# Expert results scattered home slot by slot, and layer 1's context values projected behind the last slot

### What does this kernel compute?

```python
def _moe(x, rw, rb, w1, b1, w2, b2):
    xf = x.reshape(T, D)
    router_weights = softmax(xf @ rw + rb, axis=-1)
    topw, topi = top_k(router_weights, K)                  # K = 2
    topw = softmax(topw, axis=-1)
    combine = zeros((T, E)).at[arange(T)[:, None], topi].add(topw)
    h = gelu(einsum('td,edf->etf', xf, w1) + b1[:, None, :])
    eo = einsum('etf,efd->etd', h, w2) + b2[:, None, :]
    return einsum('etd,te->td', eo, combine)

def _mha(x, ctx, wq, wk, wv, wo):                          # layer 1
    v = (ctx @ wv).reshape(b, t, N_HEADS, HEAD_SIZE)
    ...
```

### What was edited?

The results no longer go to a table by slot. GpSimd also scatters the number of each pair (`token_id`, four bytes) into a table `ids` by the same `place_no`; the sync queue loads a slot's numbers into `slot_id`, and GpSimd scatters each finished slot (two DMAs of 128 rows) straight to the pair's row in `returned`. Unused rows of a slot carry numbers past the end, filled in ahead. After the last slot the sync queue loads the results with four plain DMAs of 512 KB, two for each half of the tokens. A slot's rows lie across partitions as `(p t)` instead of `(t p)`. The four value projections of layer 1's cross attention move from ahead of that attention to behind the last slot's products; ScalarE instead of VectorE copies them out, into the place of the context (`ctxT`), which nothing reads afterwards.

```diff
@@ -283,7 +283,6 @@
         steps += stack_steps("ca1", "k", u)
     for u in range(B):
         steps += split_steps("ca1", "q", u)
-    steps += [("v", "ca1", u) for u in range(B * SE // S)]
     steps += parts["C"][2] + [("mlp", "ca1"), ("out",)]
     return steps, parts
 
@@ -392,6 +391,8 @@
         slot_ef = sb("slot_ef", [1, SLOTS])
         slot_e = sb("slot_e", [1, SLOTS], U32)
 
+        no_token = lg[0:SLOTS * SLOT // (NT * E), :, :].rearrange("p t e -> p (t e)").bitcast(U32)
+
         def table(n, *shape, at=[0]):
             view = vx[:, at[0]:at[0] + n]
             at[0] += n
@@ -410,6 +411,8 @@
         ends = table(4 * (4 + E), 4, 4 + E)
         place = table(NT * E, NT, E)
         past = table(SLOTS * E, SLOTS, E)[0:1]
+        token_id = table(TOP * NT, TOP, NT).bitcast(U32)
+        slot_id = table(SLOTS * ST, SLOTS, ST).bitcast(U32)
         b2 = table(D, D)[0:E]
         combT = otok[0:E, :, :].rearrange("e t d -> e (t d)")
 
@@ -492,13 +495,17 @@
             return b * a.KT + kt
 
         def v_head(a, tile, h):
+            if a.name == "ca1":
+                at = tile * P + h % 2 * 64
+                return ctxT[:, h // 2, at:at + 64]
             if a.layer:
                 return vx[:, tile * D + h * 64:tile * D + h * 64 + 64]
             return vx[:, tile * 272 + h * 17:tile * 272 + h * 17 + 32]
 
 
         sent = nc.dram_tensor("sent", (SLOTS * SLOT, D), F32, kind="Internal").ap()
-        computed = nc.dram_tensor("computed", (SLOTS * SLOT, D), F32, kind="Internal").ap()
+        returned = nc.dram_tensor("returned", (TOP * T + SLOTS * SLOT, D), F32, kind="Internal").ap()
+        ids = nc.dram_tensor("ids", (SLOTS * SLOT, 1), U32, kind="Internal").ap()
         def bias_columns_of(att, which="kq"):
 
             return [(biasT[att + x][HALF * e:HALF * e + HALF, c:c + 1],
@@ -552,7 +559,9 @@
         b1_load = [signal(f"b1_load{i}") for i in range(2)]
         slot_in = [signal(f"slot_in{i}") for i in range(2)]
         slot_out = [signal(f"slot_out{i}") for i in range(2)]
-        back_in = [signal(f"back_in{t}") for t in range(NT)]
+        back_in = [signal(f"back_in{b}") for b in range(B)]
+        ids_out = signal("ids_out")
+        ids_in = [signal(f"ids_in{i}") for i in range(2)]
 
         a_keys, b_keys = [], []
         a_turn = {} if known is None else known["_a_turn"]
@@ -561,6 +570,9 @@
         def a_slot(key):
             return a_bank[a_turn.get(key, 0)]
 
+        def a_freed(key):
+            return act_done.when(("freed",) + key) if key[0:2] == ("v", "ca1") else a_free.when(key)
+
         def b_slot(key):
             return b_bank[b_turn.get(key, 0)]
 
@@ -581,7 +593,7 @@
             def take_a(key):
 
                 if len(a_keys) >= 2:
-                    pe.wait_ge(*a_free.when(a_keys[-2]))
+                    pe.wait_ge(*a_freed(a_keys[-2]))
                 a_keys.append(key)
                 return a_bank[(len(a_keys) - 1) % 2]
 
@@ -795,7 +807,10 @@
                 if kt == 0:
                     if before(name, b, g):
                         pe.wait_ge(*act_done.when(("evict",) + before(name, b, g)))
-                    once("a_free", a_free, ("v", name, (b + 1) * a.nk // S - 1) + (() if a.layer else (TB - 1,)))
+                    if name == "ca1":
+                        once("act_done", act_done, ("freed", "v", name, (b + 1) * a.nk // S - 1))
+                    else:
+                        once("a_free", a_free, ("v", name, (b + 1) * a.nk // S - 1) + (() if a.layer else (TB - 1,)))
                 pe.wait_ge(*b_free.when(("unit", SEGMENT[name], n0 + block - 1)))
                 w = P // a.G
                 for j in range(a.G):
@@ -932,6 +947,8 @@
                     if s + 2 < SLOTS:
                         slot_turn(s + 2)
                     slot_result(s)
+                for u in range(B * SE // S):
+                    project_tok(("v", "ca1", u), wset[ATT_NO["ca1"] % 2][:, 2], ctxT, u * S)
 
             def mlp(name):
                 def halves(i, c):
@@ -1333,9 +1350,9 @@
 
             def combine(b):
 
+                dve.wait_ge(*back_in[b].when("all"))
                 for t in range(b * TB, (b + 1) * TB):
                     x = xtok[:, t, :]
-                    dve.wait_ge(*back_in[t].when("all"))
                     for k in range(TOP):
                         dve.scalar_tensor_tensor(out=x, in0=back[:, k, t, :], scalar=small[:, 4 + k, t:t + 1], in1=x,
                                                  op0=ALU.mult, op1=ALU.add).then_inc(*vec.next(("combined", b)))
@@ -1581,6 +1598,12 @@
                         high_w("w1", s + 2)
                     if s + 1 < SLOTS:
                         high_w("w2", s + 1)
+                for u in range(B * SE // S):
+                    key = ("v", "ca1", u)
+                    act.wait_ge(*a_full.when(key))
+                    act.activation(ctxT[:, :, u * S:(u + 1) * S].rearrange("p c (t j) -> p t c j", j=P),
+                                   a_slot(key)[:, :].rearrange("p (t c j) -> p t c j", t=TB, c=DC), ACT.Identity)\
+                       .then_inc(*act_done.next(("freed",) + key))
 
             def mlp_high_x(name, hf):
                 act.wait_ge(*a_free.when(("proj", name, hf)))
@@ -1710,6 +1733,7 @@
                     .then_inc(*pool_done.next(("bo", name, b)))
 
 
+            pool.iota(no_token, pattern=[[1, NT * E]], base=TOP * T, channel_multiplier=NT * E).then_inc(*pool_done.next("no_tokens"))
             pool.wait_ge(*load["bias_rows"].when("all"))
             for b in range(B):
                 pool.wait_ge(*a_full.when(("turn_x", b)))
@@ -1768,20 +1792,28 @@
 
             def experts_step():
 
+                pool.wait_ge(*a_free.when(("route", B - 1)))
+                pool.iota(token_id[:, :, :], pattern=[[T, TOP], [P, NT]], base=0, channel_multiplier=1)\
+                    .then_inc(*pool_done.next())
+                pool.wait_ge(*pool_done.now())
                 pool.wait_ge(*vec.when("places"))
                 pool.wait_ge(*filled.when("all"))
+                pool.wait_ge(*load["small"].when("all"))
                 for t in range(NT):
                     for k in range(TOP):
                         pool.indirect_dma_start(sent, IndirectOffsetOnAxis(ap=place_no[:, k, t:t + 1], axis=0),
                                                 xtok[:, t, :], None).then_inc(*sent_out.next("all", 16))
 
-                for s in range(SLOTS - 2, SLOTS):
-                    pool.wait_ge(*slot_out[s % 2].when(s))
                 for t in range(NT):
                     for k in range(TOP):
-                        pool.indirect_dma_start(back[:, k, t, :], None, computed,
-                                                IndirectOffsetOnAxis(ap=place_no[:, k, t:t + 1], axis=0))\
-                            .then_inc(*back_in[t].next("all", 16))
+                        pool.indirect_dma_start(ids, IndirectOffsetOnAxis(ap=place_no[:, k, t:t + 1], axis=0),
+                                                token_id[:, k, t:t + 1], None).then_inc(*ids_out.next("all", 16))
+                for s in range(SLOTS):
+                    pool.wait_ge(*ids_in[s % 2].when(s))
+                    pool.wait_ge(*a_free.when(("eo", s)))
+                    for t in range(ST):
+                        pool.indirect_dma_start(returned, IndirectOffsetOnAxis(ap=slot_id[:, s, t:t + 1], axis=0),
+                                                yS[s % 2][:, t, :], None).then_inc(*slot_out[s % 2].next(s, 16))
 
             for step in STEPS:
                 kind = step[0]
@@ -1913,10 +1945,11 @@
 
             def experts_step():
 
-                def store_results(s):
-                    sp.wait_ge(*a_free.when(("eo", s)))
-                    sp.dma_start(computed[s * SLOT:(s + 1) * SLOT, :].rearrange("(t p) d -> p t d", p=P), yS[s % 2])\
-                      .then_inc(*slot_out[s % 2].next(s, 16))
+                def slot_ids(s):
+                    if s >= 2:
+                        sp.wait_ge(*slot_out[s % 2].when(s - 2))
+                    sp.dma_start(slot_id[:, s, :], ids[s * SLOT:(s + 1) * SLOT, :].rearrange("(p t) o -> p (t o)", t=ST))\
+                      .then_inc(*ids_in[s % 2].next(s, 16))
 
                 def first_weights(s):
                     if s >= 2:
@@ -1939,7 +1972,7 @@
                 def slot_tokens(s):
                     if s >= 2:
                         sp.wait_ge(*a_full.when(("xs", s - 2)))
-                    sp.dma_start(xS[s % 2], sent[s * SLOT:(s + 1) * SLOT, :].rearrange("(t p) d -> p t d", p=P))\
+                    sp.dma_start(xS[s % 2], sent[s * SLOT:(s + 1) * SLOT, :].rearrange("(p t) d -> p t d", t=ST))\
                       .then_inc(*slot_in[s % 2].next(s, 16))
 
                 experts = {}
@@ -1959,10 +1992,17 @@
                         slot_tokens(s + 1) if s + 1 >= 2 else None
                         first_weights(s + 1)
                     second_weights(s)
```

(17 more changed lines are left out.)

### What did one profiled run look like?

One profiled execution on the slowest core, in us unless ns is written; L12 is line 12 of the kernel. 1 busy time (PEld: TensorE's weight loads), 2 busy tenths in 40 slices (PEclk: granted clock), 3 DMA queues, 4 the chain that ended last, 5 costly groups with the idle time before them and its releaser, 6 DMA issues. The chain is left out here.

```text
span 1075.1 us, 15268 instructions
## 1 busy us (share of the span) xinstructions
PE 948.8 (88%) x5718; PEld 615.0 (57%) x5718; DVE 666.9 (62%) x1025; ACT 534.2 (50%) x978; POOL 116.4 (11%) x94
## 2 busy tenths in 40 slices
PE   7999999999998747799999906899799899998997
PEld 4555544333333333699999903455478565544686
DVE  4667789888885254577667634564564277755733
ACT  3455446777778602687887604333343304334521
POOL 9000300020000205000000063000100300000200
PEclk9999999999999968799999957999899999999999
DMA  8435404010200018576766330030000640110001
GB/s 268 148 126 121 72 33 139 21 52 22 100 31 12 1 40 286 184 235 211 239 206 228 109 88 1 1 118 1 1 1 1 137 98 1 61 59 0 1 1 40
DMA packets 72489, 93.85 MB, mean 87 GB/s; under 512 B 17688, under 2 KB 52256, under 8 KB 72128
## 3 DMA queue, kind: packets, MB, share of 16 engines
q1 hardware_dynamic: 70240, 88.68, 26.8%
q0 software_dynamic: 1536, 4.20, 1.2%
q10 hardware_dynamic: 640, 0.00, 0.0%
HBM read 65.86 MB, written 17.30 MB: 77 GB/s over the span
## 5 line engine op out<-in xcount | busy, mean ns | idle before, releaser
L1087 DVE TENSOR_REDUCE negmax<-a_bank 128x2 f32<-128x1024 f32 (+2 forms) x240 | 260.9, 1114 | 40.0 <-PE a_bank L738 19.3
L1502 ACT ACTIVATE probs<-b_bank 128x512 f32<-128x512 f32 (+1 forms) x302 | 163.4, 589 | 126.7 <-PE b_bank L769 67.6
L805 PE MATMUL o_bank<-probs,vx 128*32 128x512 f32 (+2 forms) x636 | 123.8, 582 | 2.3 <-ACT probs L1502 2.3
L780 PE MATMUL b_bank<-arena_r 64*128 64x512 f32 (+3 forms) x384 | 85.5, 443 | 17.8 <-ACT probs L1502 11.5
L877 PE MATMUL b_bank<-parts_r,arena_r 128*128 128x256 f32 x720 | 89.0, 283 | 2.1 <-ACT probs L1560 1.4
L889 PE MATMUL a_bank<-arena_r 128*128 128x256 f32 x720 | 89.7, 285 | 0.0
L877 PEld LDWEIGHTS b_bank<-parts_r,arena_r 128*128 128x128 f32 x720 | 87.0, 191 | 2.9 <-ACT probs L1560 1.9
L889 PEld LDWEIGHTS a_bank<-arena_r 128*128 128x128 f32 x720 | 87.2, 192 | 0.0
L780 PEld LDWEIGHTS b_bank<-arena_r 64*128 64x128 f32 x384 | 37.6, 185 | 84.1 <-ACT probs L1502 49.2
L726 PE MATMUL a_bank<-arena_r 64*128 64x512 f32 (+3 forms) x384 | 82.0, 435 | 3.7 <-DVE negmax L1087 1.9
L1291 DVE TENSOR_TENSOR arena_r<-arena,arena_r 128x2048 fp32r<-128x2048 f32 x30 | 67.6, 2289 | 16.2 <-ACT arena_r L1551 16.2
(11 more groups left out here) (196 smaller groups left out, 1437.6 us busy)
## 6 DMA issues: line engine op xcount, KB each, us to landing
arena<-in_L_xattn_e_w SPq DMA_DIRECT2D x30, 1024.0 KB, 5.4
arena_r<-parts_r SPq DMA_DIRECT2D x42, 256.0 KB
arena_r<-scratch_kr SPq DMA_DIRECT2D x24, 256.0 KB, 10.5
scratch_kr<-parts_r SPq DMA_DIRECT2D x8, 512.0 KB
sent<-in_ctx SPq DMA_DIRECT2D x15, 256.0 KB, 3.1
oT<-sent SPq DMA_DIRECT2D x15, 256.0 KB, 4.1
arena_r<-scratch_k SPq DMA_DIRECT2D x12, 256.0 KB, 4.5
arena<-in_ctx SPq DMA_DIRECT2D x2, 1024.0 KB, 8.0
```

What stands on the lines that cost most here:

```text
L780: mm = pe.matmul(banks[e][:, i * w:(i + 1) * w], k, q, start=True, stop=not a.causal, skip_group_check=i > 0)
L805: mm = pe.matmul(o_bank[at:at + w, q0:S], v_head(a, v_tile(a, b, kt), g * a.G + j), p, start=(kt == 0), stop=(kt == a.KT - 1), tile_positi ...
L1087: dve.tensor_reduce(negmax[:, gi % 2, half, qt, j:j + a.per_job], scores, AX.X, ALU.max, negate=True).then_inc(*a_free.next(step))
L1502: act.activation(prob_bufs[n % ring][:, 0:w], b_slot(key)[:, 0:w], ACT.Exp, scale=a.scale)\
```

### How long did it take before?

| | |
|---|---|
| time, median of 3 (range) | 1077.32 us (1076.93 to 1081.02) |
| the profiled execution | 1076.83 us, span 1075.1 us |
| TensorE / VectorE / ScalarE / GpSimd busy | 88% / 62% / 50% / 11% of the span |
| mean granted TensorE clock | 0.949 of full speed |
| result copies in the slots' loop, first to last | 462.39 to 620.57 us, one every 11.85 us |
| weight load of an expert, 1024 KB, issue to landing | 5.4 us |
| load of a slot's tokens, 256 KB, issue to landing | 4.1 us |
| 24 loads of layer 1's cross attention keys | issued from 842.68 us on, over 14.93 us |
| chain that ended last, largest | TensorE 33%, ScalarE 3%, VectorE 3% |

### What was predicted before the run?

Two stretches, the expert results' return and layer 1's value projections, were taken to bound the end, one engine working while others wait. Gains 13 + 5 + 1 = 19 us off 1077.3 gave 1058.5 us, between 1051 and 1067.

### What happened to the run time?

New time over old: 0.990, so faster.

The changed kernel takes 1067.14 us (median of 4 runs, 1062.65 to 1074.80) against 1078.03 us for the kernel before on the same occasion: a ratio of 0.990, 95% interval 0.9871 to 0.9929. It is faster by about 11 us, where 19 were forecast, and ends 0.14 us above the range that was given (1051 to 1067). The profiled execution took 1070.55 us, span 1068.8 us.

What follows compares the result with a forecast made beforehand.

Steps and rivals of the forecast that it cites:

- The scattered return: Behind the last slot: two scatters and plain loads replace 16 gathers, reciprocal deviation at about 638.5 us, saving 5 us.
- Moving the value projections: Ahead of layer 1's cross attention: first score could begin between 854.3 and 856.8 instead of 868.04 us, saving 12 to 13 us.
- the keys did bind: At the first cross attention score: something taken off the gain for keys still landing, leaving 12 to 13 us.
- the sum: Whole kernel: 13 + 5 + 1 = 19 us off 1077.3, so 1058.5 us.
- One more microsecond: Behind the return: TensorE comes to the layer's first products less long idle, saving 1 us more.
- The result scatters in the slots' loop: In the slots' loop: two scatters per slot have over 11 us each and should hide.
- the price of the row numbers: Four-byte scatters of row numbers: no term in the sum, named only as landing late in the case for a slower kernel.
- its rival: Slots' loop: late row-number scatters starve slots, or result scatters delay copies some 2 us per slot; about 1085 us; slower 0.03.

### Why was the prediction right and wrong?

The main cause: the change makes two gains and pays for one of them with a new cost. It is faster because the four value projections, 14.08 us of TensorE ahead of the cross attention, moved into the wait behind the last slot: with them alone moved the kernel took 1070.74 us against 1078.76. The scattered return adds nothing because the 16 scatters of four-byte row numbers, which it needs to find the tokens' rows, slow the plain loads that run beside them: with the return alone the kernel took 1078.13 us, and the whole change without those scatters, whose results then land in the order of the slots, took 1062.04.

- Moving the value projections was forecast to bring 12 to 13 us, from the end of the query split to the first score of the cross attention. From the last MLP sum to the first score it is 26.10 us before and 13.58 after, 12.5 less: right, and the keys did bind, as the prediction allowed; the first score waits for their DMA. Not in the sum was that the projections had kept TensorE busy up to the scores. Without them it comes from waits, the granted clock of the first scores is 0.75 instead of 1.00, and they take 13.71 us instead of 12.01. With 21 filling products ahead of them, whose results are not used, the clock stayed at 1.00 and they took 11.49. The step's size is 12.5 - 1.7 = 10.8 us, not 13.
- The scattered return was forecast to bring the layer norm's reciprocal deviation 5 us closer to the last result copy. It came 5.9 us closer, 17.52 instead of 23.39 us, and for the reason given: GpSimd is no longer behind its gathers, and four plain loads bring the rows.
- One more microsecond, from TensorE being less long idle ahead of the next layer, did not come: the stretch from that deviation to the self attention's values is 24.07 us before and 24.14 after, at a granted clock of 0.78 and 0.71. TensorE still waited 7 us between the last value projection and the turned tokens.
- The result scatters in the slots' loop "should hide", and do: with the row numbers' scatters left out of the change the loop took 180.41 us with 28 of the result scatters in it, against 180.40 before.
- The step that failed is the price of the row numbers. The sum had no term for their scatters; the prediction met them only in its rival, as a wait: that they "land so late that the sync queue, which waits for them ..., starves the slots". The sync queue's waits in the changed kernel show none for them. What they cost is the time of the loads beside them: the first tokens' loads took 10.8 us, against 7.2 without the scatters and 6.1 in the kernel before, and the stretch from the row numbers to the first products 39.73 instead of 33.60. Without the scatters it is 34.17. Held back until the first tokens were there, they hit the expert weights instead (17.6 us a load where 5.4 is usual), the slots' loop grew by 10.8 us, and the kernel took 1071.04; only there did the sync queue wait for them, 13.2 us, and nothing on TensorE or ScalarE waited behind it. The term that the sum left at nothing is 5.6 to 6.1 us, just what the return gains. How the scatters hold the loads back stays open: for over 4 us of the wait for the second load the DMA engines were less than a tenth busy, so it is not that they were full.

The new order of a slot's rows over the partitions is not the cause: alone in the kernel before it left the time at 1078.45 us, against 1078.76.

The forecast's own arithmetic is off by a trifle (1077.3 - 19 is 1058.3, not 1058.5). The sum with these corrections is 10.8 + 5.9 - 6.1 = 10.6 us, and 10.9 were measured. That these agree so well is partly luck: the changed kernel's four runs lie between 1062.65 and 1074.80 us, and what spreads them is open. In the execution that was profiled the span fell by only 6.3 us. Long stretches that the change does not touch have different lengths with the granted clock (from the second group's maxima in the cross attention to the end 195.0 at 0.97 and 197.4 at 0.95), but in the profiled executions that is at most 5 us of it.

The Trainium skill, "DMA: Bandwidth & Descriptors", Specifications, names 512 bytes as the smallest transfer at line rate and says that a smaller one is read and written back. In the trace the small ones were the slower: a scatter of 128 four-byte numbers took 7.0 us to land, one of 128 rows of 1 KB 3.6, though not beside the same loads. Whether reading and writing back is why the loads on the other queue took longer, no run here shows.

### What carries over to other kernels?

Price a DMA of few bytes in many pieces by what runs beside it, not by its own bytes or its own wait: look up the landing times of the loads in the same window, and look for a place where no load is on the path. Moving the scatters here by some 10 us only moved their cost to other loads. Work moved into a long enough wait of another engine leaves the path up to whatever binds next (here 12.5 of 14.1 us, then the keys' loads), but the place it leaves may run at a lower clock without it. When one part of a change seems to gain in its own stretch and the whole does not, add up the stretches of both traces from end to end before believing either.

### What did the runs show of the hardware that was not expected?

- 16 scatters of 128 four-byte numbers, 8 KB in all, stretched 256 KB loads on another queue from 7.2 us (the same kernel without them) to 10.8 and, moved by some 10 us, 1 MB loads from 5.4 to 17.6 us. Their own queue held only 2.3% of the DMA engines' time in the 22 us around the slowed token loads, and for 4.4 us of it all queues together held less than a tenth with a load still under way. So the busy share of a queue does not show what it costs the others.
- Issuing such a scatter (512 bytes) cost GpSimd the same 0.96 us as one of 128 rows of 1 KB.
- The clock of the first scores went with what TensorE did before them. Behind 14.08 us of projections it was 1.00, the upper level (2.4 GHz). In the changed kernel, where TensorE had waited 2.3 us between query chunks and 2.5 us for the keys, it was 0.75, a mean between the levels of 1.2 and 2.4 GHz. With 21 filling products in these waits it stayed at 1.00, although 2.1 us of the wait for the keys were left.
